# Splitting the scaled x and the attention output of a transformer block: two parts from one full value on GpSimd

### What does this kernel compute?

```python
xn = _modulate(_layernorm(x, ln1_w, ln1_b), shift_a, scale_a)
q = (xn @ wq + bq).reshape(B, S, H, hd).transpose(0, 2, 1, 3)
...
attn = jax.nn.softmax(scores, axis=-1)
out = jnp.einsum('bhqk,bhkd->bhqd', attn, v)
out = out.transpose(0, 2, 1, 3).reshape(B, S, D)
x = residual + (out @ wo + bo)
...
h = jax.nn.gelu(xn @ w1 + b1, approximate=False)
x = residual + (h @ w2 + b2)
```

### What was edited?

ScalarE writes the full value of the scaled x (`xm_full`) and of the attention output (`at_full`) to SBUF, once. GpSimd makes the rounded part by adding zero, waits for it, and subtracts it from the full value for the rest. VectorE's `take_x` and `take_attn` are gone. On GpSimd the splits of x stand between the placings of the values of a batch, and those of the attention output stand behind the splits of the next batch's query and key; the last batch's stand in the hidden layer's loop. TensorE's list and its waits are as they were.

```diff
--- before.py
+++ after.py
@@ -79,6 +79,7 @@
             pass
         at_hi, at_lo = sb("at_hi", [P, C, S // 2], F32R), sb("at_lo", [P, C, S // 2], F32R)
         xm_hi, xm_lo = sb("xm_hi", [P, C, S], F32R), sb("xm_lo", [P, C, S], F32R)
+        xm_full, at_full = sb("xm_full", [P, C, S]), sb("at_full", [P, C, S // 2])
         q_hi, q_lo = sb("q_hi", [P, 2, S], F32R), sb("q_lo", [P, 2, S])
         k_hi, k_lo = sb("k_hi", [P, 2, S], F32R), sb("k_lo", [P, 2, S])
         pv_sb = sb("pv_sb", [P, S])
@@ -158,6 +159,7 @@
 
         var_eps_ok, rstd_ok, resid_ok, v_ok = sem("var_eps_ok"), sem("rstd_ok"), sem("resid_ok"), sem("v_ok")
         qk_lo_ok, qk_hi_ok, centred_ok = sem("qk_lo_ok"), sem("qk_hi_ok"), sem("centred_ok")
+        xm_split, at_split = sem("xm_split"), sem("at_split")
 
         bn2_ok, stats2_ok, xhat2_ok = sem("bn2_ok"), sem("stats2_ok"), sem("xhat2_ok")
         var_eps2_ok, rstd2_ok = sem("var_eps2_ok"), sem("rstd2_ok")
@@ -335,6 +337,23 @@
                 r = resid[:, one(b), :, :].rearrange("p b t d -> p (b t) d")
                 pool.tensor_tensor(r, r, bias, ALU.add).then_inc(done, 1)
 
+            def split_x(b, c):
+
+                wait(pool, xm_hi_ok, 2 * b + c + 1)
+                full = xm_full[:, c, :]
+                pool.tensor_tensor(xm_hi[:, c, :], full, zero[:, 0:1].to_broadcast([P, S]), ALU.add).then_inc(xm_split, 1)
+                wait(pool, xm_split, 2 * b + c + 1)
+                pool.tensor_tensor(xm_lo[:, c, :], full, xm_hi[:, c, :].bitcast(F32), ALU.subtract).then_inc(xm_lo_ok, 1)
+
+            def split_attn(b, half):
+
+                wait(pool, at_hi_ok, 2 * b + half + 1)
+                full = at_full[:, :, :]
+                pool.tensor_tensor(at_hi[:, :, :], full, zero[:, 0:1, None].to_broadcast([P, C, S // 2]),
+                                   ALU.add).then_inc(at_split, 1)
+                wait(pool, at_split, 2 * b + half + 1)
+                pool.tensor_tensor(at_lo[:, :, :], full, at_hi[:, :, :].bitcast(F32), ALU.subtract).then_inc(at_lo_ok, 1)
+
             def split_qk(b, n):
 
                 hi, lo = ((q_hi, q_lo), (k_hi, k_lo))[n % 2]
@@ -344,9 +363,9 @@
                 wait(pool, qk_hi_ok, 4 * b + n + 1)
                 pool.tensor_tensor(lo, lo, hi.bitcast(F32), ALU.subtract).then_inc(qk_lo_ok, 1)
 
-            def place_values(b):
-
-                for kt in range(T):
+            def place_values(b, tiles):
+
+                for kt in tiles:
                     if kt % 2 == 0:
                         wait(pool, v_next_ok, 2 * b + kt // 2 + 1)
                         if isinstance(b, int) and b == 0:
@@ -367,6 +386,8 @@
 
             pool.memset(k_stack[:, :, :, :].bitcast(F32), 1.0).then_inc(consts_ok, 1)
             inverse_root(0, stats_ok, var_eps_ok, rstd_ok)
+            split_x(0, 0)
+            split_x(0, 1)
             split_qk(0, 0)
             split_qk(0, 1)
 
@@ -397,10 +418,19 @@
                     if isinstance(i, int) and i == 0:
                         pool.wait_ge(bc_in, 32)
                     add_bo(i)
-                    place_values(i)
+                    place_values(i, (0,))
+                    if live(i + 1, B):
+                        split_x(i + 1, 0)
+                    place_values(i, (1,))
+                    if live(i + 1, B):
+                        split_x(i + 1, 1)
+                    place_values(i, (2, 3))
                 if live(i + 1, B):
                     split_qk(i + 1, 0)
                     split_qk(i + 1, 1)
+                if live(i - 1, B) and live(i, B):
+                    split_attn(i - 1, 0)
+                    split_attn(i - 1, 1)
 
             over_batches(pool, batch)
 
@@ -415,6 +445,8 @@
                             add_b2(j)
                         elif f == 1:
                             add_b2(j)
+                        if isinstance(j, int) and j == 0 and f in (2, 4):
+                            split_attn(B - 1, f // 4)
                         wait(pool, h_ok, n + 1)
                         wait(pool, w2_mm, n - HB + 1)
                         pool.tensor_tensor(h_lo[:, f % HB, :], h_full[:, f % HB, :],
@@ -433,7 +465,7 @@
 
                 wait(act, x_turned, 2 * b + c + 1)
                 wait(act, gain_ok, b + 1)
-                act.activation(xm_hi[:, c, :], bank[:, :], ACT.Identity,
+                act.activation(xm_full[:, c, :], bank[:, :], ACT.Identity,
                                scale=gain_now[:, 0, c:c + 1]).then_inc(xm_hi_ok, 1)
 
             def take_qk(b, n, bank=work):
@@ -458,7 +490,7 @@
                 wait(act, attn_turned, 2 * b + half + 1)
                 wait(act, v_bias_ok, b + 1)
                 for c in range(C):
-                    last = act.activation(at_hi[:, c, :], work[:, S // 2 * c:S // 2 * (c + 1)], ACT.Identity,
+                    last = act.activation(at_full[:, c, :], work[:, S // 2 * c:S // 2 * (c + 1)], ACT.Identity,
                                           bias=v_bias_now[:, c:c + 1])
                 last.then_inc(at_hi_ok, 1)
 
@@ -608,22 +640,9 @@
                 wait(dve, qk_ok, 4 * b)
                 dve.tensor_copy(qk_bias_now[:, :, None], qk_bias[:, :, one(b)]).then_inc(qk_bias_ok, 1)
 
-            def take_x(b, c, bank=work):
-                wait(dve, xm_hi_ok, 2 * b + c + 1)
-                dve.scalar_tensor_tensor(xm_lo[:, c, :], bank[:, :], gain_now[:, 0, c:c + 1],
-                                         xm_hi[:, c, :].bitcast(F32), ALU.mult, ALU.subtract).then_inc(xm_lo_ok, 1)
-
             def value_bias_columns(b):
 
                 dve.tensor_copy(v_bias_now[:, :, None], v_bias[:, :, one(b)]).then_inc(v_bias_ok, 1)
-
-            def take_attn(b, half):
-                wait(dve, at_hi_ok, 2 * b + half + 1)
-                for c in range(C):
-                    last = dve.scalar_tensor_tensor(at_lo[:, c, :], work[:, S // 2 * c:S // 2 * (c + 1)],
-                                                    v_bias_now[:, c:c + 1], at_hi[:, c, :].bitcast(F32),
-                                                    ALU.add, ALU.subtract)
-                last.then_inc(at_lo_ok, 1)
 
             def take_x1(b, half):
 
@@ -713,8 +732,6 @@
             modulation(0, scores[0], 0, 1)
             weight_lo(0)
             weight_lo(1)
-            take_x(0, 0)
-            take_x(0, 1, shifted[0])
             dve.wait_ge(bias_mm, 1)
             dve.tensor_tensor(qk_bias[:, :, :], scores[1][:, 0:2 * C * B].rearrange("p (n b) -> p n b", b=B),
                               vec_cols[:, n_vec:n_vec + 2 * C, None].to_broadcast([P, 2 * C, B]),
@@ -761,11 +778,7 @@
                                 mean_variance(i + 1, stats_ok)
                             if (g, t) == (1, 0):
                                 bias_columns(i + 1)
-                            if (g, t) in ((1, 9), (1, 13)):
-                                take_x(i + 1, int((g, t) == (1, 13)))
                         if live(i - 1, B):
-                            if (g, t) in ((3, 1), (3, 9)):
-                                take_attn(i - 1, int((g, t) == (3, 9)))
                             if (g, t) in ((3, 5), (3, 13)):
                                 take_x1(i - 1, int((g, t) == (3, 13)))
                         if live(i - 1, B) and (g, t) == (2, TILES - 1):
@@ -805,7 +818,6 @@
                     mean_variance(j + 1, stats2_ok)
                     if isinstance(j, int) and j == 0:
                         for half in range(2):
-                            take_attn(B - 1, half)
                             take_x1(B - 1, half)
                     normalise(j + 1, range(T), rstd2_ok, x2_turned, xhat2_ok)
                 if live(j - 1, B):
```

### Where does the old version spend its time?

One profiled execution on the slowest core, in us unless ns is written; L12 is line 12 of the kernel. 1 busy time (PEld: TensorE's weight loads), 2 busy tenths in 40 slices (PEclk: granted clock), 3 DMA queues, 4 the chain that ended last, 5 costly groups with the idle time before them and its releaser, 6 DMA issues.

```text
span 730.1 us, 13994 instructions
## 1 busy us (share of the span) xinstructions
PE 701.3 (96%) x4304; PEld 435.5 (60%) x4304; DVE 488.8 (67%) x937; ACT 445.3 (61%) x830; POOL 273.3 (37%) x234
## 2 busy tenths in 40 slices
PE   7898999999999999999999999989999999999997
PEld 7874335445454454444444545434378999999996
DVE  4178688897897888888879789788233546445410
ACT  3203677767776776876776777776954455444542
POOL 3662215206306114322520620310054566646653
PEclk8665899999999999999999999999999999999999
DMA  8322421222122212221222112220000000000001
GB/s 308 103 56 69 149 57 46 59 70 49 44 60 60 56 44 51 66 59 44 51 62 63 44 44 56 70 52 2 3 1 1 30 30 0 29 29 29 29 1 57
DMA packets 25143, 38.93 MB, mean 53 GB/s; under 512 B 6646, under 2 KB 10012, under 8 KB 25116
## 3 DMA queue, kind: packets, MB, share of 16 engines
q1 hardware_dynamic: 22876, 32.82, 17.3%
q10 hardware_dynamic: 2240, 5.77, 2.0%
HBM read 8.67 MB, written 4.19 MB: 18 GB/s over the span
## 4 chain that ended last, share of the span: by engine, by line
PE 85%; DVE 5%; issue 3%; ACT 2%; SPq 1%; POOL 1%; DMA 1%; DVEq 0%; ACTq 0%
PE pv L903 16%; PE shifted L936 15%; PE work L835 14%; PE scores L835 12%; PE scores L921 8%; PE shifted L1113 6%; PE pv L1113 3%; PE scores L1113 3%; DVE neg_max L741 3%; ACT probs L484 2%; PE work L875 1%; PE work L892 1%; PE work L854 1%; SPq L297 1%; PE pv L988 1%
## 5 line engine op out<-in xcount | busy, mean ns | idle before, releaser
L741 DVE TENSOR_REDUCE neg_max<-scores 128x1 f32<-128x512 f32 x512 | 329.9, 684 | 88.4 <-PE scores L921 87.0
L484 ACT ACTIVATE probs<-shifted 128x512 f32<-128x512 f32 x496 | 272.6, 600 | 82.8 <-PE shifted L936 81.5
L936 PE MATMUL shifted<-q_stack,k_stack 50*128 50x512 f32 x496 | 201.8, 469 | 4.7 <-ACT probs L484 3.7
L921 PE MATMUL scores<-k_stack,q_stack 48*128 48x512 f32 x512 | 195.1, 467 | 10.2 <-DVE m_lo L637 7.4
L936 PEld LDWEIGHTS shifted<-q_stack,k_stack 50*128 50x128 f32 x496 | 82.8, 186 | 140.3 <-ACT probs L484 117.2
L903 PE MATMUL pv<-probs,v_ones 128*32 128x512 f32 x1024 | 138.0, 611 | 0.8 <-ACT probs L484 0.7
L420 POOL TENSOR_TENSOR q_stack<-probs,q_stack 128x512 fp32r<-128x512 f32 x64 | 82.8, 1298 | 100.8 <-ACT probs L560 95.7
L557 ACT ACTIVATE q_stack<-scores,b_now 128x512 fp32r<-128x512 f32 x64 | 44.1, 690 | 86.9 <-PE scores L835 86.9
L921 PEld LDWEIGHTS scores<-k_stack,q_stack 48*128 48x128 f32 x512 | 78.2, 191 | 20.8 <-DVE m_lo L637 12.6
L329 POOL TENSOR_TENSOR rstd<-mean_var,eps 128x4 f32<-128x4 f32 x16 | 3.2, 201 | 165.5 <-DVE mean_var L587 165.5
L596 DVE TENSOR_SCALAR xhat<-resid,mean_var,rstd 128x256 f32 (+1 forms) x36 | 36.6, 1077 | 23.6 <-POOL rstd L331 23.6
(11 more groups left out here) (171 smaller groups left out, 1192.5 us busy)
## 6 DMA issues: line engine op xcount, KB each, us to landing
q_stack<-q_hi SPq DMA_DIRECT2D x128, 64.0 KB, 2.3
k_stack<-k_hi SPq DMA_DIRECT2D x128, 64.0 KB, 2.3
q_stack<-q_lo SPq DMA_DIRECT2D x64, 64.0 KB, 2.3
k_stack<-k_lo SPq DMA_DIRECT2D x64, 64.0 KB, 2.3
out_dram<-resid ACTq DMA_DIRECT2D x8, 512.0 KB, 2.7
probs<-in_L_cond_w_dram SPq DMA_DIRECT2D x2, 1024.0 KB, 9.9
resid<-in_x_dram SPq DMA_DIRECT2D x1, 2048.0 KB, 7.7
resid<-in_x_dram SPq DMA_DIRECT2D x1, 1536.0 KB, 15.5
```

What stands on the lines that cost most here:

```text
L484: act.activation(probs[:, kt % 2, h, :], ring[t % len(ring)][:, :], ACT.Exp, scale=float(HD) ** -0.5).then_inc(exp_ok, 1)
L741: dve.tensor_reduce(neg_max[:, g % 2, col:col + 1], score_bank(g, t)[:, :], AX.X, ALU.max, negate=True).then_inc(max_ok, 1)
L921: pe.matmul(score_bank(g, t)[:, :], q_stack[rows, g, pair, P * qt:P * qt + P], k_stack[rows, g, pair, :], start=True, stop=True).then_inc( ...
L936: pe.matmul(ring[t % len(ring)][:, :], k_stack[rows, slot, pair, P * kt:P * kt + P], q_stack[rows, slot, pair, :], start=True, stop=True). ...
```

### What were the times without the change?

| | before |
|---|---|
| time, median of 3 runs | 732.78 us (728.24 to 739.09) |
| profiled execution: its own time, span | 732.24 us, 730.1 us |
| mean granted TensorE clock | 0.964 |
| busy: TensorE, VectorE, ScalarE, GpSimd | 96%, 67%, 61%, 37% |
| chain that ended last: TensorE, VectorE, ScalarE, GpSimd | 85%, 5%, 2%, 1% |
| VectorE maximum of one tile (L741), x512 | mean 684 ns |
| ScalarE exponential of one tile (L484), x496 | mean 600 ns |

### What was predicted before the run?

TensorE, 96% busy, was taken to bound the kernel. Stalls of 29 us in seven batches, plus 2 to 4 us for the last attention output, less 5 to 8 us back, gave net about +26 us: 758 us, range 746 to 768.

### What happened to the run time?

The edit cost 5.4% of the run time.

The changed kernel takes 772.87 us (median of 4 runs, 769.32 to 775.3) against 734.45 us before (4 runs): a ratio of 1.0541, interval 1.0489 to 1.0593, or 38 us more. The forecast was 758 us, 746 to 768.

What follows compares the result with a forecast made beforehand.

Steps and rivals of the forecast that it cites:

- TensorE waits for a longer chain: Turns of x and attention projections: GpSimd's two passes deliver the rest part late, 1.0 us and about 1.1 us each.
- four places of each batch: Two waits for x, 1.0 us each, and two for the attention output, 1.1 us each; 29 us in seven batches.
- VectorE's relief: Around the turns of x VectorE, packed full, gives up passes, so some of each stall is caught up: 5 to 8 us back.
- the last attention output: In the hidden layer its split stands among GpSimd's work, behind its other passes, for 2 to 4 us more.
- the setup would pay nothing: At the start of the run, the setup was claimed to pay nothing.
- the stalls of the seven batches: TensorE's late starts at x and the attention projection, 2 x 1.0 + 2 x 1.1 us a batch, give 29 us.

### Why was the prediction right about the direction and too low?

**The main cause, predicted and shown: TensorE waits for a longer chain.** The prediction said that GpSimd, which makes rounded part and rest in two passes, would deliver the rest about 1 us too late at four places of each batch. In the changed kernel those waits come to about 26 us, the main part of a loss of 38 us (772.9 against 734.5 us). GpSimd's passes take 1.04 and 1.27 us where VectorE's single one took 0.74; the turn after a turn of x moved from 3.10 to 4.05 us (4.1 forecast), and a batch from 58.98 to 62.83 us, 27 us in seven batches where 29 were forecast, before anything was paid back. With x alone on GpSimd a batch was 1.7 to 1.9 us longer, with the attention output alone 2.1 us. That for x it is the wait and not GpSimd's work was shown by letting TensorE reuse the bank as soon as ScalarE has read it, with the same work on GpSimd: 756.7 us instead of 772.9, and a batch as short as with x on VectorE (61.17 against 61.09 us). For the attention output no such run was made; there it rests on the waits in the trace, 1.0 us each, twice a batch. The Trainium skill, "GPSIMD Engine Reference", section 3.1, has a two-input elementwise pass about twice as slow on GpSimd as on VectorE; the trace agrees roughly: GpSimd's subtraction of 128x512 took 1.27 us, a VectorE subtraction of that size with both inputs in SBUF 0.68 us, a factor of 1.9, and the VectorE pass that it replaced, which is of another form, 0.74 us, a factor of 1.7.

**The step that failed first: VectorE's relief would pay back 5 to 8 us.** It paid back nothing. The prediction read VectorE as packed around the turns of x, which it was, and took that for pacing. TensorE paced: with its wait for the rest part of x taken away and VectorE still without its passes for x, the two turns were 3.09 us apart, as before the change, and VectorE waited 0.54 us of that for scores. With passes of the old length put back on VectorE and all else as in the changed kernel, a batch took 62.90 us against 62.83. That kernel took 774.8 us against 772.9, and GpSimd's waits for the passes put back, 2.1 us in all, can account for that. In the changed kernel VectorE is busy for 17 us less, and its maximum waits 49 us longer for scores (136.3 against 87.0 us over the run). That VectorE could be packed without holding TensorE up fits the kernel, in which TensorE may run four score tiles ahead; this was not tested by itself.

**A term that was mis-sized: the last attention output, forecast at 2 to 4 us, cost 8.6.** From the first turn of the hidden layer to its first turn into the score banks the changed kernel takes 44.6 us, the old one 36.0. GpSimd works in order, and its split stood behind a reciprocal root, a bias addition of 2.36 us and a rest part of the hidden layer, so that TensorE stood still for 5.25 us. Then TensorE ran at 1.2 GHz for 5.7 us: its matmuls of 256 columns came 0.21 us apart instead of 0.12, and the granted clock from 577.6 to 583.3 us was 0.50. These two and a second wait of 0.6 us make up nearly the whole: the projection and the next product took about 2.5 us longer at the low clock, 5.25 + 2.5 + 0.6 = 8.4 us. In the three other kernels that kept this split where it was, this stretch grew by 7.4 to 8.2 us, and with the attention output back on VectorE it took 36.0 us. With the split moved ahead of root and bias, the clock stayed at full and 5.5 us came back. The Trainium skill, "TensorE: Matmul & The Clock Gate", part 1, says that an idle TensorE falls back to 1.2 GHz; the trace agrees, as the matmuls right behind the wait show.

**A step that was wrong: the setup would pay nothing.** TensorE starts on the first biases 2.8 us later, counted from VectorE's first weight pass (4.60 against 1.84 us), and GpSimd's first centring of x comes 2.3 us later. The second figure alone would prove little, as that centring lies between 46.0 and 54.0 us in the profiles of the seven kernels. The prediction looked at whether GpSimd ends its split of the first x in time, which it does, and not at what VectorE does beside it. Four small subtractions on VectorE, with both inputs in SBUF, took 2.80 us while GpSimd ran and 0.89 us when GpSimd was held back until they were done; TensorE, which waits for them, came 2.8 us earlier relative to their start. The Trainium skill, "SBUF — State Buffer", section "Who interferes with whom", says that a VectorE instruction with two SBUF inputs contends with a GpSimd instruction that reads SBUF, and that one with at most one SBUF input outside the two-port modes does not. The trace agrees with both: VectorE's maximum, which reads PSUM, took 684 ns before and after, and the VectorE pass for x that was put back, with one input in PSUM and one in SBUF, took 0.74 us beside a GpSimd pass, as before the change.

**How the miss adds up.** The forecast was 26 us, the loss 38. The relief that did not come is 5 to 8 us, the last attention output 5 to 6 us, the setup 2 to 3 us; the stalls of the seven batches were put 2 us too high. These make up the 12 us between them.

**What stays open.** The parts measured, about 27 + 8.6 + 2.3 us, make 38 us, near the difference of the medians. Between the profiled executions there are 42 us. Of the other 4 us, some 3 lie between the first and the second centring of x, where the clock was lower for longer (0.57 against 0.67 granted from 38 to 82 us), and 1 in a dip of the clock further on. From the first to the second centring it took 64.1 to 66.3 us in the profiles of the four kernels in which TensorE waits for GpSimd's rest part of x, and 58.5 to 60.7 us in those of the three in which it does not. The wait itself accounts for some 2 us of that. One of these three is the changed kernel with only that wait taken away (58.5 us). So the rest seems to come with the wait, through the clock; but there is one profile of each, and how the wait would lower the clock was not shown. The time of one and the same program also differs with the granted clock (with the attention output alone on GpSimd 750.5 us at 0.967, 757 to 759 us at 0.953 to 0.958).

### What carries over to other kernels?

Before a pass is moved to an engine with room, follow the chain from its producer to the consumer that waits, and compare its length with the distance between the two uses of the buffer. The room in the other engine's busy share says nothing: here it had 63% free, and a chain with 0.6 us to spare grew by 1.5 us. If the new chain frees a buffer early, as the full copy in SBUF does here, the wait for the buffer should move to the pass that last reads it; here that gave back 16 us. An engine that is busy throughout a stretch need not pace it: look whether another one waits for it. In an in-order queue the place of a pass counts as much as its length.

### What was not expected of the hardware?

A GpSimd pass of 1.1 to 1.4 us beside VectorE subtractions of 0.28 us held single ones up to 1.35 us; the GpSimd passes themselves grew only from 1.04 to 1.14 us and from 1.27 to 1.40 us. The waits of 1 us, four to a batch, left TensorE's clock at full in four of the five steady batches behind the second centring (steps of 62.8 to 63.0 us). In the other one, of 65.4 us, it dipped to 0.83 over 20 us, as it dipped once before the change, to 0.84 over 11 us. Behind the one wait of 5.25 us the granted clock was 0.50 for 5.7 us, which did not happen where that wait was gone; so the wait cost about half as much again as it lasted.
